# Expert tokens padded to half blocks of 128, two half blocks with experts of their own in each unit of 256

### What does this kernel compute?

```python
x = x + L0_xattn(layernorm(x), ctx, ...)
x = x + L0_ffn(layernorm(x), ...)        # the mixture, below
x = x + L1_xattn(layernorm(x), ctx, ...)
x = x + L1_ffn(layernorm(x), ...)

def L0_ffn(hidden_states, ...):
    x = hidden_states.reshape(-1, H)                       # 1792 x 256
    scores = sigmoid(x @ gate_w)                           # 32 experts, 4 groups
    ...                                                    # 2 groups are struck out
    _, selected_experts = top_k(masked_scores, 6)
    weights = take(scores, selected_experts) / sum
    sort_idx = argsort(selected_experts.ravel())
    xs = repeat(x, 6, axis=0)[sort_idx]
    g = ragged_dot(xs, w_gate, group_sizes)                # 256 -> 176
    u = ragged_dot(xs, w_up, group_sizes)                  # 256 -> 176
    d = ragged_dot(silu(g) * u, w_down, group_sizes)       # 176 -> 256
    expert_out = sum(unsort(d).reshape(T, 6, H) * weights[..., None], axis=1)
    shared = silu(x @ sw_gate) * (x @ sw_up) @ sw_down
    return expert_out + shared
```

### What does the change do?

An expert's tokens are padded to multiples of 128 instead of 256. There are 84 + 32 = 116 half blocks, and a unit of 256 rows holds two of them, with experts of their own: 58 routed units. The transposes, ScalarE's, VectorE's and GpSimd's work and the store of a unit stay as they are. TensorE's up part runs once for each half, with 128 columns each: 36 matmuls of 128 columns in place of 18 of 256. The down part already worked on 128 rows at a time and keeps its 10 matmuls. The expert list grows from 19 words to 29; 14 are loaded into registers at the start and 15 after 28 units. The first 16 units use two new experts each, and the last 11 experts are split one in every routed unit.

```diff
--- before.py
+++ after.py
@@ -28,13 +28,15 @@
 EPG, NG, TOPG, TOPK = 8, 4, 2, 6
 MT = M - 128
 BT = 256
-NBX = TOK * TOPK // BT + NE
+ST = 128
+NSUB = TOK * TOPK // ST + NE
+NBX = NSUB * ST // BT
 NBS = TOK // BT
 NB = NBX + NBS
 NU = NBX + 2 * NBS
 LAG = 2
 PACK = 4
-NWORD = -(-NBX // PACK)
+NWORD = -(-NSUB // PACK)
 F = 1024
 FB = F // 128
 WS = 64.0
@@ -1151,7 +1153,7 @@
 
             dve.wait_ge(s["counted"], 1)
             passed(dve, gate)
-            own(nc.vector.tensor_scalar(need[:], pN[0:NE, 0:128], 1.0 / BT, 0.5 - 0.5 / BT, ALU.mult, ALU.add)).done()
+            own(nc.vector.tensor_scalar(need[:], pN[0:NE, 0:128], 1.0 / ST, 0.5 - 0.5 / ST, ALU.mult, ALU.add)).done()
             own(nc.vector.tensor_scalar(need[:], need[:], 1.0, None, ALU.max)).done()
             nc.vector.tensor_scalar(need16[:], need[:], MAGIC, MAGIC, ALU.add, ALU.subtract).then_inc(s["padded"], 1)
 
@@ -1159,7 +1161,7 @@
             passed(dve, gate)
             starts = pX[0:TT, 0:NE].unsqueeze(1).to_broadcast([TT, NT, NE])
             own(nc.vector.tensor_copy(slot[:], pL[0:TT, :].rearrange("p (t e) -> p t e", e=NE))).done()
-            own(nc.vector.scalar_tensor_tensor(slot[:], starts, float(BT), slot[:], ALU.mult, ALU.add)).done()
+            own(nc.vector.scalar_tensor_tensor(slot[:], starts, float(ST), slot[:], ALU.mult, ALU.add)).done()
             own(nc.vector.scalar_tensor_tensor(g.slot[:], slot[:], 1.0, er[:, :, 0:NE], ALU.add, ALU.mult)).done()
             for t in range(NT):
                 own(nc.vector.max(s8[:, t], g.slot[:, t]))
@@ -1241,7 +1243,7 @@
     STG = 3
     EARLY = 21
     AHEAD = 4
-    LONG = NSH + 2 * (NE - EARLY)
+    LONG = NSH + (NE - EARLY) // 2 * 2 + 2
     FIRST = [NE, NE + 1]
     LINE = FIRST + list(range(NE))
     AT = {e: n for n, e in enumerate(LINE)}
@@ -1314,8 +1316,8 @@
                 return FIRST
             if 0 <= u < NSH:
                 return list(range(EARLY * u // NSH, EARLY * (u + 1) // NSH))
-            n = EARLY + (u - NSH) // 2
-            return [n] if u >= NSH and u % 2 == 0 and n < NE else []
+            n = EARLY + u - NSH
+            return [n] if u >= NSH and n < NE else []
 
         def load_x(eng, gate, tile):
             v, vk, _ = tokens_of(tile)
@@ -1554,17 +1556,21 @@
 
         @block.tensor
         def _(pe):
-            def up(tile, e):
+            def up(tile, experts_of):
                 u, k, _ = tile
                 _, vk, vhalf = tokens_of(tile)
                 pe.wait_ge(x_in[vk], 16 * vhalf + 16)
 
                 wait(pe, s["h_ready"], 2 * (u - 1))
-                for n in range(3):
-                    out = ps[k][n] if n < 2 else ps[k][n][0:64 + MT]
-                    for c in range(KC):
-                        last = three_products(nc, out, columns(e, 0, n, c), columns(e, 1, n, c), xb[:, vk, 0, c],
-                                              xb[:, vk, 1, c], start=(c == 0), stop=(c == KC - 1))
+                size = TC // len(experts_of)
+                for b, e in enumerate(experts_of):
+                    cols = slice(b * size, (b + 1) * size)
+                    for n in range(3):
+                        out = ps[k][n][:, cols] if n < 2 else ps[k][n][0:64 + MT, cols]
+                        for c in range(KC):
+                            last = three_products(nc, out, columns(e, 0, n, c), columns(e, 1, n, c),
+                                                  xb[:, vk, 0, c, cols], xb[:, vk, 1, c, cols],
+                                                  start=(c == 0), stop=(c == KC - 1))
                 last.then_inc(s["up_done"], 1)
 
             def down_part(out, k, e, cols, first, final):
@@ -1575,14 +1581,14 @@
                                             start=False, stop=(final and n == 1))
                 return last
 
-            def down(tile, e):
+            def down(tile, experts_of):
                 u, k, _ = tile
                 v, vk, _ = tokens_of(tile)
                 pe.wait_ge(s["h_lo"], 2 * u + 2)
 
                 wait(pe, s["y_ready"], v - 1)
                 for b in range(SB):
-                    last = down_part(pd[vk][:, b], k, e, slice(b * 128, (b + 1) * 128), True, True)
+                    last = down_part(pd[vk][:, b], k, experts_of[b], slice(b * 128, (b + 1) * 128), True, True)
                 last.then_inc(s["down_done"], 1)
 
             def down_shared(v):
@@ -1594,12 +1600,19 @@
                         last = down_part(pd[v % 2][:, b], k, NE + k, slice(b * 128, (b + 1) * 128), k == 0, k == 1)
                 last.then_inc(s["down_done"], 2)
 
-            _, words = nc.values_load_multi_w_load_instructions(
-                g.be[0:1, 0:NWORD], [mybir.EngineType.PE], min_val=0, max_val=NE ** PACK - 1)
+            def load_words(first, end):
+
+                _, loaded = nc.values_load_multi_w_load_instructions(
+                    g.be[0:1, first:end], [mybir.EngineType.PE], min_val=0, max_val=NE ** PACK - 1)
+                for n, word in enumerate(loaded):
+                    words[first + n] = word
+
+            words = {}
+            load_words(0, NWORD // 2)
             pe.wait_ge(s["zeroed"], 2)
             pe.wait_ge(s["w_lo"], 8)
             for u in range(NSH):
-                up((u, u % 2, u // 2), NE + u % 2)
+                up((u, u % 2, u // 2), (NE + u % 2,))
                 if u > LAG and u % 2:
                     down_shared((u - LAG) // 2)
 
@@ -1612,19 +1625,26 @@
                     experts[t] = (word // NE ** (t % PACK)) % NE
                 return experts[t]
 
+            def both(t):
+
+                return expert(2 * t), expert(2 * t + 1)
+
             for t in range(NBX):
+                if 2 * t == NWORD // 2 * PACK:
+
+                    load_words(NWORD // 2, NWORD)
                 tile = (t + NSH, t % 2, (t + NSH) // 2)
-                if t < NE:
-
-                    pe.wait_ge(s["w_lo"], 4 * AT[t] + 4)
-                up(tile, expert(t))
+                if 2 * t < NE:
+
+                    pe.wait_ge(s["w_lo"], 4 * AT[2 * t + 1] + 4)
+                up(tile, both(t))
                 if t >= LAG:
-                    down(later(tile, -LAG), expert(t - LAG))
+                    down(later(tile, -LAG), both(t - LAG))
                 elif t == LAG - 1:
                     down_shared(NBS - 1)
             for t in range(NBX - LAG, NBX):
                 u = t + NSH
-                down((u, u % 2, u // 2), expert(t))
+                down((u, u % 2, u // 2), both(t))
 
 
 def q1_phase(nc, g, io):
```

### Where does the old version spend its time?

The page is one execution under the profiler, slowest core; times in us unless marked ns, Lnnn a source line. Parts: engine busy times, 40 slices in busy tenths (PEclk is TensorE's granted clock), DMA queues, the critical chain, the costliest instruction groups (busy, mean ns, idle before and its releaser), DMA issues. The chain is left out here.

```text
span 4505.4 us, 102740 instructions
## 1 busy us (share of the span) xinstructions
PE 3831.0 (85%) x34578; PEld 2946.1 (65%) x34578; DVE 3457.5 (77%) x5405; ACT 2418.6 (54%) x4087; POOL 2745.0 (61%) x2148
## 2 busy tenths in 40 slices
PE   5659999999999999999997825892199999999945
PEld 3427777767777777777776813782167777777734
DVE  4658888878888887888885236645789999999957
ACT  4625555555555555555554014441168888888833
POOL 5667877767767776777871244345635555655532
PEclk8879999999999999999999957996599999999956
DMA  6257778868878787788774537764345545455410
GB/s 247 106 125 164 166 169 175 167 149 171 165 165 166 164 168 160 159 171 176 165 158 115 173 111 191 182 167 118 111 127 132 129 132 129 132 127 133 112 33 26
DMA packets 1236085, 657.20 MB, mean 146 GB/s; under 512 B 1087825, under 2 KB 1162449, under 8 KB 1230654
## 3 DMA queue, kind: packets, MB, share of 16 engines
q1 hardware_dynamic: 1218654, 606.60, 58.4%
q0 software_dynamic: 9216, 22.03, 1.7%
q10 hardware_dynamic: 7760, 22.55, 1.4%
HBM read 187.16 MB, written 142.34 MB: 73 GB/s over the span
## 5 line engine op out<-in xcount | busy, mean ns | idle before, releaser
L113 PE MATMUL a_pa<-a_pTh,a_ch 125*128 125x224 f16 x3072 | 798.3, 260 | 24.1 <-issue 12.4
L2024 POOL TENSOR_TENSOR b_pTl<-b_pe,b_pTh 125x1344 f16<-125x1344 f32 x192 | 539.8, 2812 | 427.6 <-ACT b_pTh L2083 393.5
L115 PE MATMUL a_pa<-a_pTh,a_cl 125*128 125x224 f16 x3072 | 797.6, 260 | 0.0
L114 PE MATMUL a_pa<-a_pTl,a_ch 125*128 125x224 f16 x3072 | 797.4, 260 | 0.0
L704 ACT ACTIVATE a_pr<-a_pr,a_nmax 112x1500 f32<-112x1500 f32 x256 | 395.1, 1543 | 561.5 <-DVE a_nmax L783 561.5
L832 POOL TENSOR_TENSOR a_ksq<-a_kb 125x512 f32<-125x512 f32 x384 | 434.4, 1131 | 282.3 <-DVE a_kb L765 207.4
L849 POOL TENSOR_TENSOR a_kb<-a_kb,a_rk 125x512 f32<-125x512 f32 x384 | 511.3, 1331 | 68.5 <-POOL a_kb L849 34.3
L783 DVE CUSTOM_DVE_ANT_0 a_pr<-a_ps,a_mask 112x1500 f32<-112x1500 f32 x256 | 439.6, 1717 | 128.7 <-PE a_ps L115 128.6
L797 DVE SCALAR_TENSOR_TENSOR a_pl<-a_pr,a_inv,a_ph 112x1500 f16<-112x1500 f32 x256 | 508.5, 1987 | 12.8 <-ACT a_ph L711 11.3
L2129 DVE TENSOR_REDUCE b_mx<-b_ps 112x3 f32<-112x1500 f32 x256 | 438.8, 1714 | 51.4 <-PE b_ps L2206 50.8
L2076 ACT ACTIVATE b_pe<-b_pt 125x448 f32<-125x448 f32 x768 | 393.3, 541 | 110.4 <-PE b_pt L2228 105.0
(11 more groups left out here) (377 smaller groups left out, 10823.2 us busy)
## 6 DMA issues: line engine op xcount, KB each, us to landing
b_ks<-b_kn SPq DMA_DIRECT2D x768, 93.8 KB
scratch_cT<-a_cT SPq DMA_DIRECT2D x64, 768.0 KB
b_cT<-scratch_cT SPq DMA_DIRECT2D x32, 1536.0 KB
a_ctx<-ctx SPq DMA_DIRECT2D x128, 360.0 KB
scratch_xd<-q_zero ACTq DMA_DIRECT2D x4, 4736.0 KB
scratch_yd<-e_y SPq DMA_DIRECT2D x74, 256.0 KB
scratch_oT<-a_ot SPq DMA_DIRECT2D x16, 896.0 KB, 4.5
m_oT<-scratch_oT SPq DMA_DIRECT2D x16, 896.0 KB
```

Of the source, the lines that this page charges most:

```text
L113: nc.tensor.matmul(out, a_hi, b_hi, start=start, stop=False)
L114: nc.tensor.matmul(out, a_hi, b_lo, start=False, stop=False)
L115: return nc.tensor.matmul(out, a_lo, b_hi, start=False, stop=stop)
L2024: nc.gpsimd.tensor_tensor(pTl[:, n % 2, :, 0:RP], pe_[:, n % NP], pTh[:, n % 2, :, 0:RP], ALU.subtract).then_inc(s["l_pool"], 1)
```

### How long did it take before?

| what | value |
|---|---|
| median of three runs | 4452.03 us (4446.91 to 4460.81) |
| span of the profiled execution | 4505.4 us |
| TensorE matmul busy over the whole span | 3831.0 us (85%) |
| VectorE busy over the whole span | 3457.5 us (77%) |
| routed blocks, first up matmul to start of the last down matmul | 2803.0 to 3062.4 us of the span |
| blocks of routed experts | 74 |
| SyncE's stores of results of routed blocks | 74 of 256.0 KB |

### What was expected?

TensorE was taken to set the routed blocks' pace: 11 x 5.0 + 47 x 3.35 = 212 us, plus 8 us, makes 220 us against 259 us before. That is 39 us off: 4413 us, 4396 to 4436 us in 8 cases of 10.

### What happened to the run time?

The kernel now needs 0.79% more time.

The change makes the kernel slower: 4492.69 us median (4487.47 to 4493.69, four runs) against 4453.55 us (4446.91 to 4460.81), a ratio of 1.0079 with a 95% interval of 1.0063 to 1.0096, or 39.1 us more.

The account below looks back on a forecast made before the run.

Parts of the forecast that it names:

- TensorE sets the pace of a block: Routed blocks before the change: TensorE busy 19.4 of 20 us, 28 matmuls of 256 columns, a block every 3.06 us.
- 36 matmuls of 128 columns cost what 18 of 256 did: Up part of a routed unit: time goes by columns and weight loads hide, 0.05 us a matmul against 0.11 us.
- each register operation taken at its 46 ns: TensorE's load queue: two operations a group leave 0.07 us for issue; estimated 0.18 us a group, 3.35 us a unit.
- The units in which the last experts are split: First routed units: 11 instead of 22, transposes ordered behind weights waiting for a staging slot; put at 5.0 us each.
- The pace of 4.4 us a block: Kernel before, while experts are still split: 127 matmuls in 20 us, 4.4 us a block.
- First expert waits and second load of words: Routed stretch: 8 us added to the units' sum for the first expert waits and the second load of words.
- The rival of the prediction: Routed units: register operations and issue hold 128-column matmuls at 0.11 us; 5.0 us a unit, 4484 us; chance of slower 0.05.

### Why was the prediction wrong?

The prediction was 4413 us, 39 us faster; the kernel took 4492.69 us, 39 us slower.

**The main cause.** A unit of 256 rows with two experts needs twice the weight addresses, each computed by a register operation in TensorE's load queue, and the matmuls of 128 columns are too short to hide them. A group of three products with two such operations takes 0.249 us of that queue; three matmuls of 256 columns last 0.327 us, three of 128 only 0.166 us. So a unit took 4.48 us, where a block of one expert had taken 3.06 us, and 58 units took 40 us longer than the 74 blocks. With the experts fixed at build time (wrong ones, in the output), so that the matmuls stayed and the register operations for their addresses were gone, the changed kernel took 4430.9 us in place of 4492.7 us, 62 us less and faster than the kernel before (4456 us in the same rounds). The same edit in the kernel before took its time only from 4456.0 to 4451.0 us.

**That TensorE sets the pace of a block, 28 matmuls of 256 columns in 3.06 us, was right.** The median interval in the kernel before is 3.06 us, with or without register operations.

**That 36 matmuls of 128 columns cost what 18 of 256 did, by columns, with the weight loads hidden, was right as far as it went.** With fixed experts they follow each other after 0.055 us and a unit takes 3.11 us. In the Trainium skill, "TensorE: Matmul & The Clock Gate", section "Wait — 56ns, not 53.3ns?", back-to-back matmuls of 128 columns start 55.6 ns apart at the warm clock; this trace agrees (0.055 us). The same page's section "Back-to-back issue gap" gives about 81 ns for a 128-column matmul with its weight load in a real kernel. The changed kernel shows that size (0.249 us for three, 83 ns each), but not for that reason: with the weight loads kept and the register operations gone it is 55 ns, and the measurement decides.

**The step that failed: each register operation taken at its 46 ns, and so 0.18 us for a group of three products and 3.35 us a unit.** The operations were counted rightly, 12 a block before and 24 a unit after. But 46 ns is only the time that the profile draws for one; the weight load behind it starts 95 ns after it does, and the next operation 124 ns after. (The stated terms, 12 x 0.18 us and ten matmuls of 0.11 us, make 3.26 us; the other 0.09 us of the 3.35 us are not accounted for.) Two operations make 0.249 us a group. Twelve groups and ten down matmuls of 0.109 us are 4.08 us, gaps between them add 0.4 us, and a unit takes 4.48 us. On 47 units that is 47 x 1.13 = 53 us too little in the sum. The trace of before already held the pace: register operations start at 3024.56, 3024.68, 3024.81 and 3024.93 us, 124 ns apart and drawn at 46 ns, hidden behind matmuls of 256 columns.

**The units in which the last experts are split were put at 5.0 us each, 55 us for 11; measured are 67.3 us for nine intervals, and two more of 4.48 us make 76 us.** The mechanism was right: a unit's transpose stood behind weights that waited for a staging slot, and the units came in pairs 14 to 16 us apart. The size was 21 us too small. With the transposes issued first, the kernel took 4476.7 us, 16 us less. The pace of 4.4 us a block that the prediction gave for the kernel before while experts are split was that of one stretch of 20 us: its first 22 intervals sum to 80.7 us, 3.7 us each. The prediction also left out that the granted clock would fall while TensorE waited; it was 0.75 on average in the first 72 us of these units, and its share of the 21 us was not separated.

**First expert waits and second load of words, put at 8 us: right in size.** The second load alone costs 8.3 us: the matmuls stop for 8.4 us, and the next ones run at the lower clock, 0.107 us apart, while the register operations of the unit after run ahead. The two misses, 53 and 21 us, turn the predicted 39 us off into 35 us more; 39 us were measured.

**The rival of the prediction, matmuls of 128 columns held at the 0.11 us of 256 by register operations and issue, 5.0 us a unit and 4484 us, had the right cause.** Its size was too large: 0.083 us a matmul and 4.48 us a unit were measured. That its 291 us for 58 units is also the measured stretch is luck, as it leaves out the paired units and the second load of words, 35 us together. To price it, the start of the weight load behind a register operation had to be read, not the operation's duration.

**The whole stretch.** By intervals: 16 units fewer at 3.06 us are -49 us; 57 intervals longer by 1.42 us are +81 us; time above that pace is 27 + 8 = 35 us against 244.6 - 73 x 3.06 = 21 us in the kernel before with fixed experts, +14 us. That makes +46 us, and the traces show 290.8 - 244.6 = 46 us; 1 us of it is given back ahead of these units and 3 us behind them.

"Perfetto Trace Analysis" in the Trainium skill, section "Identifying the Most-Contended Engine", warns that matmul busy time is no measure of how close TensorE is to its limit. These traces agree: it is 19.8 of 20 us in the changed kernel and 19.6 of 20 us with fixed experts, with 207 and 284 matmuls of the same shapes.

### What carries over to other kernels?

Before matmuls are made shorter, count the register operations that stand between them in TensorE's queue and price each by the distance from its start to the next one's in a stretch where the queue is the limit (0.12 us here), not by its drawn duration; they cost nothing only while the columns between them last longer or the queue has run ahead. Halving tiles to save padding doubles the addresses, so reuse an address over several matmuls, or compute it where long matmuls leave the queue time to run ahead. When a schedule is compressed, look at what an in-order queue holds behind a wait: here the transposes stood behind a staging slot that was freed just in time, and changing that order gave 16 us back.

### What did the runs show of the hardware?

- A register operation in TensorE's load queue, drawn at 46 ns, held the next weight load back to 95 ns after its own start, and followed the one before it after 124 ns, both where it held the matmuls up and where the queue ran ahead of them.
- A 128-column matmul with a weight load of its own from a register address took 0.055 us where the address was reused, no more than with a fixed address.
- With one expert a block and its columns split, a first half at 0.25 us a group and one whose queue had run ahead (0.055 us a matmul from the start) stood side by side in the same kernel: the queue used the time of the 256-column down matmuls for the addresses of the next block. The changed kernel did the same only where its matmuls had run at the lower clock: at 2804 to 2810 us (granted 0.50) it got ahead, and the unit at 2810.5 us ran at 0.055 us a matmul.
- Loading 15 words into TensorE's registers in the middle of the units cost 8.3 us: a load from memory of 3.84 us, then 0.28 us a word (an operation drawn at 146 ns and an assert at 18 ns), with the matmuls stopped for 8.4 us and the granted clock at 0.50 for the unit behind.
